# First cross attention of a two-layer decoder: the rounding of the exponentials goes from VectorE to GpSimd, and two of three copies of the transposed probabilities go from ScalarE to VectorE

## The chip, the cores and the metric

The kernel runs on one core of a Trainium2 chip. The metric is device time in microseconds (us) of one execution. The engines are named as the profile names them: PE (TensorE, with PEld for its weight loads), DVE (VectorE), ACT (ScalarE), POOL (GpSimd) and SP (SyncE). Each engine works through its own list of instructions in order; engines order themselves against one another by waiting for semaphores to reach a count.

## The reference

Six sublayers, each added to its input and normalised: a Mamba-like mixer, a first cross attention, a feed-forward, a grouped-query attention, a second cross attention and a mixture of experts. The change lies in the first cross attention:

```python
B, N, C = x.shape                       # 8, 256, 256
H, hd = (NUM_HEADS, HEAD_DIM)           # 16, 16
q = (x @ Wq + bq).reshape(1, B * N, H, hd)
kv = (cond @ Wkv + bkv).reshape(1, -1, 2, H, hd)
k, v = (kv[:, :, 0], kv[:, :, 1])
...
q = _fq_sym(q, axis=-1)
k = _fq_sym(k, axis=-1)
v = _fq_sym(v, axis=2)
attn = jnp.einsum('bhqd,bhkd->bhqk', q, k)
attn = jax.nn.softmax(attn.astype(jnp.float32), axis=-1)
attn = _fq_unsigned(attn, axis=-1)
out = jnp.einsum('bhqk,bhkd->bhqd', attn, v)
...
return out @ Wp + bp
```

All 2048 queries look at all 512 keys (8 contexts of 64) in 16 heads. `_fq_sym` rounds to 127 levels on each side; `_fq_unsigned` divides a row of probabilities by its largest value over 255 and rounds to an integer. The kernel gets these integers straight from the exponential: with the row's maximum as the bias and the logarithm of 255 added, the exponential of a score lies between 0 and 255, and rounding it gives the integer.

## The kernel before

The stages run one after the other. `xattn0_queries` handles the queries of the first cross attention in 8 batches of 256 rows, each two tiles of 128 rows. A batch has `ND` = 16 steps; a step is one tile and one pair of heads, so 128 rows by 2 heads by 512 keys. A step passes through six stations, each a semaphore:

- `score` (PE, L1168): two matmuls give the scores in `ps`, one of two PSUM buffers.
- `maxed` (DVE, L1299 and L1302): the negated row maximum over 128x1024 scores, and from it, for each head, the bias `nmax`.
- `exp` (ACT, L1246): two exponentials write `ex`, one of three SBUF buffers, in float32, and their row sums (the trace shows an extra accumulator read behind each).
- `rnd` (DVE, L1308): adds and takes away `ROUND` = 1.5 * 2**23, which rounds to an integer, and writes `pr` in bfloat16, one of two buffers.
- `turn_pr` (PE, L1177): eight 128x128 transposes into `pa`, one of two PSUM buffers in bfloat16.
- `keep` (ACT, L1253): copies `pa` to SBUF as `prT`, one of two buffers; `mix` (PE, L1189) then multiplies it with the values into `po`.

The order on each engine is written out by time slots: `slots()` counts 16 slots a turn, and a table of offsets says in which slot a station of a step stands (SCORE 15, TOP and EXP 16, ROUNDED 17, TURN and KEEP 18, MIX 19, each plus the step's number). So in one slot PE has the transposes of step n, the scores of step n+3 and the mix of step n-1; ACT has `keep` of n and `exp` of n+2; DVE has `maxed` of n+2 and `rnd` of n+1. The scores of a step wait until the exponentials of two steps ahead of it have freed their `ps` buffer.

Once a batch there is more: the query projection (`query`, PE L1141, slot 0), its scaling, absolute maximum and rounding in five parts on DVE (L1283 to L1293), two copies of the 16 rounded columns on POOL (`repeat`, L1121) and the addition of the output bias to the input rows there (`base`, L1126), the transposes of the queries with their copies on ACT (L1156, L1237), and for the batch before it the normalisation on DVE (L1312, L1315), the turn of the output with its copy on ACT (L1200, L1257), the output projection (`out`, PE L1207) and the residual addition on DVE (L1322).

Of the kernel before, what the change touches and what calls it, by code (L numbers as in the profile page):

```python
# [8 lines left out]
ALU = mybir.AluOpType  # L9
ACT = mybir.ActivationFunctionType  # L10
# [5 lines left out]
B, S = 8, 256  # L16
# [44 lines left out]
def after(eng, sem, count):  # L61

    if count > 0:
        eng.wait_ge(sem, count)
# [818 lines left out]
ROUND = 1.5 * 2.0 ** 23  # L883
# [146 lines left out]
def xattn0_queries(nc, a, r, keysT, vals, wq, wp, bq, bp):  # L1030


    with ExitStack() as ctx:
        def sb(name, shape, dt=F32):
            return ctx.enter_context(nc.sbuf_tensor("xq_" + name, shape, dt))
# [4 lines left out]
        def sem(name):  # L1040
            r.spent.append(ctx.enter_context(nc.semaphore("xq_" + name)))
            return r.spent[-1]
# [3 lines left out]
        ND = TPB * XH2  # L1046
# [12 lines left out]
        ex = [sb(f"ex{i}", [P, 2, M]) for i in range(3)]  # L1059
        pr = [sb(f"pr{i}", [P, 2, M], BF16) for i in range(2)]  # L1060
        prT = [sb(f"prT{i}", [P, 2, M], BF16) for i in range(2)]
# [4 lines left out]
        pa = [psum(f"pa{i}", [P, 2, M], BF16) for i in range(2)]  # L1066
# [11 lines left out]
        expd = sem("expd")  # L1078
        rounded = sem("rounded")
        pturned = sem("pturned")  # L1080
        pkept = sem("pkept")
        mixed = sem("mixed")
        scaled = sem("scaled")
        oturned = sem("oturned")
# [6 lines left out]
        QUERY, QUANT, QTURN = 0, (1, 2, 3, 4, 5), (9, 11)  # L1091
        SCORE, TOP, EXP, ROUNDED, TURN, KEEP, MIX = 15, 16, 16, 17, 18, 18, 19
        NORM, OTURN, OUT, ADD = 35, 36, 38, 40

        def due(turn, m, at):

            s = turn + 1 - at // SLOTS
            return s if at % SLOTS == m and 0 <= s < B else None

        def slots():  # L1100
            return [(turn, m) for turn in range(-1, B + 1) for m in range(SLOTS)]
# [11 lines left out]
        @block.gpsimd  # L1113
        def _(pool):
            pool.memset(qparts[:], 0.0).then_inc(cleared, 1)
            pool.wait_ge(cleared, 1)

            def repeat(s):
                pool.wait_ge(rounded_q, s + 1)
                for c in range(1, 3):  # L1120
                    ins = pool.tensor_copy(qparts[:, :, c * XD:(c + 1) * XD], qparts[:, :, 0:XD])  # L1121
                ins.then_inc(quantised, 1)

            def base(s):
                for u in range(TPB):
                    ins = pool.tensor_tensor(r.x[:, s * TPB + u, :], r.x[:, s * TPB + u, :], bp[:], ALU.add)  # L1126
                ins.then_inc(based, 1)

            for s in range(B):
                repeat(s)  # L1130
                base(s)

        @block.tensor
        def _(pe):
# [36 lines left out]

            def turn_pr(s, d):
                pe.wait_ge(rounded, s * ND + d + 1)
                after(pe, pkept, s * ND + d - 1)
                for par in range(2):
                    for c in range(KM):
                        mm = pe.transpose(pa[d % 2][:, par, c * P:(c + 1) * P], pr[d % 2][:, par, c * P:(c + 1) * P], r.identb[:])  # L1177
                mm.then_inc(pturned, 1)

            def mix(s, d):  # L1180
                u, h2 = divmod(d, XH2)
                pe.wait_ge(pkept, s * ND + d + 1)
                if d == 0:

                    after(pe, scaled, s)
                for par in range(2):
                    h = 2 * h2 + par
                    for c in range(KM):
                        mm = pe.matmul(po[:, u, h * XD:(h + 1) * XD], prT[d % 2][:, par, c * P:(c + 1) * P],  # L1189
                                       vals[:, c, h * XD:(h + 1) * XD], start=(c == 0), stop=(c == KM - 1))  # L1190
                mm.then_inc(mixed, 1)
# [39 lines left out]
        @block.scalar  # L1231
        def _(act):

            def qkeep(s, u):
                act.wait_ge(qturned, s * TPB + u + 1)

                act.activation(qT[s % 2][u][:].rearrange("p h k -> p (h k)"), pt[:].rearrange("p u e -> p (u e)").bitcast(BF16),  # L1237
                               ACT.Copy).then_inc(qkept, 1)

            def exp(s, d):  # L1240
                act.wait_ge(topped, s * ND + d + 1)

                after(act, rounded, s * ND + d - 2)
                for par in range(2):
                    at = 2 * d + par
                    ins = act.activation(ex[(s * ND + d) % 3][:, par, :], ps[d % 2][:, par, :], ACT.Exp, bias=nmax[s % 2][:, at:at + 1],  # L1246
                                         scale=qs[s % 2][:, at:at + 1], accum_out=tot[s % 2][:, at:at + 1])
                ins.then_inc(expd, 1)

            def keep(s, d):  # L1250
                act.wait_ge(pturned, s * ND + d + 1)
                after(act, mixed, s * ND + d - 1)
                act.activation(prT[d % 2][:], pa[d % 2][:], ACT.Copy).then_inc(pkept, 1)  # L1253

            def okeep(s):
                act.wait_ge(oturned, s + 1)
                act.activation(oT[:], pt[:], ACT.Copy).then_inc(okept, 1)  # L1257

            for turn, m in slots():
                for d in range(ND):  # L1260
                    if (s := due(turn, m, KEEP + d)) is not None:
                        keep(s, d)
                for d in range(ND):
                    if (s := due(turn, m, EXP + d)) is not None:
                        exp(s, d)
                if (s := due(turn, m, OTURN)) is not None:
                    okeep(s)
                for u in range(TPB):
                    if (s := due(turn, m, QTURN[u])) is not None:
                        qkeep(s, u)  # L1270

        @block.vector
        def _(dve):
# [28 lines left out]
                    ins = dve.tensor_scalar(nmax[s % 2][:, one:one + 1], top[:, one:one + 1], qs[s % 2][:, one:one + 1], LN255, ALU.mult, ALU.add)  # L1302
                ins.then_inc(topped, 1)

            def rnd(s, d):
                dve.wait_ge(expd, s * ND + d + 1)
                after(dve, pturned, s * ND + d - 1)
                dve.tensor_scalar(pr[d % 2][:], ex[(s * ND + d) % 3][:], ROUND, ROUND, ALU.add, ALU.subtract).then_inc(rounded, 1)  # L1308

            def normalise(s):  # L1310
                dve.wait_ge(mixed, (s + 1) * ND)
# [12 lines left out]
            for turn, m in slots():  # L1324
                for d in range(ND):
                    if (s := due(turn, m, TOP + d)) is not None:
                        maxed(s, d)
                for d in range(ND):
                    if (s := due(turn, m, ROUNDED + d)) is not None:
                        rnd(s, d)  # L1330
                if (s := due(turn, m, NORM)) is not None:
                    normalise(s)
                if (s := due(turn, m, ADD)) is not None:
                    add(s)
                for part in range(5):
                    if (s := due(turn, m, QUANT[part])) is not None:
                        quantise(s, part)
# [1828 lines left out]
```

## Time and profile before

| What | Value |
|---|---|
| median of 3 runs | 3174.79 us (3174.63 to 3174.85) |
| span of the profiled execution, first to last instruction | 3169.4 us |
| what lies around the span, by the median | 5.4 us |
| busy over the span: PE, DVE, ACT, POOL | 2515.6, 1877.0, 1637.9, 886.9 us |
| busy from 1240 to 1625 us (385 us): PE, DVE, ACT, POOL | 267.41, 311.46, 334.51, 22.97 us |

The profile gives one execution; the median comes from others, and the 5.4 us between them is taken as fixed. The stage of the change lies between about 1233 and 1629 us of the span. Shares of the whole span are averages over stages with different limits, so the last line of the table is the one that describes this stage. Instruction durations in the trace can overlap the next one on the same engine; where a rate matters, the distance between starts is read instead.

### The profile page before, as it was taken

The numbers are of one execution on the slowest core, as the hardware profiler recorded it, in microseconds if no ns is written. First come the engines' busy times: TensorE is split into PE (matmuls) and PEld (weight loads), VectorE is DVE, ScalarE is ACT, GpSimd is POOL, SyncE is SP. The second block draws the span as 40 slices with busy tenths as digits, with TensorE's granted clock in tenths as the row PEclk, the third lists the DMA queues.
The fourth block names the chain that finished last, engine by engine and source line by source line (L and its number), as shares of the span: only waits on it lengthen the run. The fifth ranks groups of instructions, "written<-read, shape, count | busy, mean of one in ns | idle before, by whom it ended". The sixth has DMA issues, their size and how long they took to land. (4 is left out here: it accounts for less than half of the span.)

```text
span 3169.4 us, 45421 instructions
## 1 busy us (share of the span) xinstructions
PE 2515.6 (79%) x12893; PEld 1567.5 (49%) x12895; DVE 1877.0 (59%) x3887; ACT 1637.9 (52%) x3615; POOL 886.9 (28%) x746
## 2 busy tenths in 40 slices
PE   4799999888999994767669568887587565888883
PEld 2466666555666663444445333332354322555552
DVE  4688888687888877888851367773322531223334
ACT  2577777566777763888951136654255300223331
POOL 0344444333444441000000200000100056444443
PEclk8999999999999996666669769898689777999997
DMA  1122121003221105700010000000100053677875
GB/s 64 54 56 32 61 61 40 8 9 92 41 57 51 41 14 178 250 1 1 1 32 0 19 1 1 1 1 1 24 1 0 1 164 117 151 160 177 175 169 126
DMA packets 127067, 192.63 MB, mean 61 GB/s; under 512 B 17552, under 2 KB 88208, under 8 KB 125584
## 3 DMA queue, kind: packets, MB, share of 16 engines
q1 hardware_dynamic: 83696, 134.71, 14.9%
q0 software_dynamic: 23616, 33.24, 5.9%
q10 hardware_dynamic: 19584, 22.57, 2.6%
q8 instruction: 87, 1.43, 0.2%
q14 instruction: 84, 0.69, 0.1%
HBM read 123.23 MB, written 67.25 MB: 60 GB/s over the span
## 5 line engine op out<-in xcount | busy, mean ns | idle before, releaser
L238 DVE SCALAR_TENSOR_TENSOR h_pre<-h_px,h_par,h_pre 128x510 f32<-128x510 f32 (+2 forms) x384 | 286.2, 745 | 131.4 <-ACT h_pre L679 111.3
L572 POOL TENSOR_TENSOR h_mix<-h_decay,cb 128x768 f32<-128x768 f32 x128 | 235.3, 1839 | 420.9 <-ACT h_decay L660 420.9
L2885 POOL DMA_INDIRECT moe_sums<-ex_y,ex_sidx x132 | 205.5, 1556 | 244.4 <-DVE ex_y L3064 220.8
L604 PE MATMUL h_px<-x_cols,h_w 128*128 128x512 f32 x512 | 246.3, 604 | 21.5 <-DMA h_d<-d_skip 21.5
L609 PE MATMUL h_pz<-x_cols,h_w 128*128 128x512 f32 x512 | 241.4, 594 | 11.6 <-DVE h_gate L718 11.5
L639 PE MATMUL h_po<-h_wo,h_h 128*128 128x256 f32 x1024 | 241.7, 380 | 3.2 <-issue 3.2
L691 ACT ACTIVATE h_xt<-h_pxt,h_sel 128x128 f32<-128x128 f32 x512 | 145.9, 367 | 147.0 <-PE h_pxt L628 147.0
L2937 PE MATMUL ex_pg<-ex_w,ex_xT 128*128 x528 | 193.5, 489 | 21.0 <-ACT ex_xT L2993 7.2
L1246 ACT ACTIVATE xq_ex<-xq_ps,xq_nmax,xq_qs 128x512 f32<-128x512 f32 x256 | 205.3, 846 | 3.3 <-DVE xq_nmax L1302 3.2
L3054 DVE COPY ex_wt<-ex_xg 128x1 f32 x132 | 20.3, 154 | 300.8 <-DMA moe_sums<-ex_y,ex_sidx 271.4
L639 PEld LDWEIGHTS h_po<-h_wo,h_h 128*128 128x128 f32 x1024 | 184.9, 190 | 23.6 <-issue 3.6
L660 ACT ACTIVATE h_decay<-h_decay,h_less 128x128 f32<-128x128 f32 x512 | 177.5, 402 | 0.0
L836 POOL TENSOR_TENSOR norm_rstd<-norm_mv,mhalf 128x4 f32<-128x4 f32 x24 | 28.5, 1187 | 497.5 <-DVE norm_mv L815 497.3
L1299 DVE TENSOR_REDUCE xq_top<-xq_ps 128x2 f32<-128x1024 f32 x128 | 156.4, 1222 | 18.7 <-PE xq_ps L1168 15.6
L609 PEld LDWEIGHTS h_pz<-x_cols,h_w 128*128 128x128 f32 x512 | 96.9, 190 | 137.7 <-issue 119.5
L2030 DVE TENSOR_REDUCE at_nmax<-at_pd 128x4 f32<-128x1024 f32 (+1 forms) x96 | 117.3, 1222 | 77.0 <-PE at_pd L1760 75.0
L1253 ACT ACTIVATE xq_prT<-xq_pa 128x1024 bf16<-128x1024 bf16 x128 | 138.8, 1084 | 40.5 <-PE xq_pa L1177 40.2
L238 DVE SCALAR_TENSOR_TENSOR b_bc_pre<-b_ps,b_bc_par,b_bc_pre 128x510 f32<-128x510 f32 (+2 forms) x192 | 138.3, 744 | 30.6 <-ACT b_bc_pre L381 20.7
L2953 PE MATMUL ex_po<-ex_wd,ex_hT 88*128 x528 | 141.9, 391 | 15.8 <-issue 13.5
L619 PE MATMUL h_py<-h_mix,h_xt 128*128 128x256 f32 x512 | 152.9, 380 | 0.3 <-DVE h_h L745 0.2
L2998 ACT ACTIVATE ex_gate<-ex_pg 128x176 f32<-128x176 f32 x132 | 41.9, 317 | 200.9 <-PE ex_pg L2937 147.3
L604 PEld LDWEIGHTS h_px<-x_cols,h_w 128*128 128x128 f32 x512 | 95.5, 192 | 89.8 <-issue 63.3
(393 smaller groups left out, 5721.9 us busy)
## 6 DMA issues: line engine op xcount, KB each, us to landing
h_cumb<-cum_rows SPq DMA_DIRECT2D x32, 1024.0 KB, 8.4
moe_tiles<-blank SPq DMA_DIRECT2D x4, 6642.0 KB, 44.1
ex_w<-moe_w SPq DMA_DIRECT2D x64, 352.0 KB
ex_xg<-moe_tiles ACTq DMA_DIRECT2D x136, 162.0 KB, 2.8
ex_wd<-moe_wd SPq DMA_DIRECT2D x64, 176.0 KB
h_w<-w_xg SPq DMA_DIRECT2D x8, 1024.0 KB, 11.1
moe_sums<-blank SPq DMA_DIRECT2D x2, 2176.0 KB, 26.7
h_wo<-w_out SPq DMA_DIRECT2D x8, 512.0 KB, 11.0
```

The source lines that it names most:

```text
L238: ins = dve.scalar_tensor_tensor(out=out[:, :, back:S], in0=src[:, :, 0:S - back], scalar=par[:, at + CK - 1 - back:at + CK - back], in1=o ...
L572: pool.tensor_tensor(mix[j % 2][:], decay[j][:], cbj, ALU.mult).then_inc(matched, 1)
L604: mm = pe.matmul(px[j % 2][:].rearrange("p u l -> p (u l)"), w_in[s.pg][:, k, j, 0, :], r.xT[:, k, s.p * 2 * S:(s.p + 1) * 2 * S], start=( ...
L609: mm = pe.matmul(pz[:], w_in[s.pg][:, k, j, 1, :], r.xT[:, k, s.p * 2 * S:(s.p + 1) * 2 * S], start=(k == 0), stop=(k == KE - 1))
L619: pe.matmul(py[:, u, :], xt[j % 2][:, u * TPB, :], mix[j % 2][:, u, 0:S], start=True, stop=False)
L639: mm = pe.matmul(po[t // TPB][:, t % TPB, :], hh[j][:, t * P:(t + 1) * P], w_out[s.pg][:, j, :], start=(j == 0 and t % TPB == 0), stop=(j ...
L660: ins = act.activation(own, own, ACT.Exp, bias=less[s.vb][:, u * TPB + b, j:j + 1])
L691: ins = act.activation(xt[j % 2][:, t, :], pxt[:, t, :], ACT.Copy, scale=sel[s.vb][:, t, 0, j:j + 1])
L1246: ins = act.activation(ex[(s * ND + d) % 3][:, par, :], ps[d % 2][:, par, :], ACT.Exp, bias=nmax[s % 2][:, at:at + 1], scale=qs[s % 2][:, ...
L1299: dve.tensor_reduce(top[:, at:at + 2], ps[d % 2][:], AX.X, ALU.max, negate=True)
L2885: pool.indirect_dma_start(out=r.sums[i % 2][:, :], out_offset=bass.IndirectOffsetOnAxis(ap=sidx[i][:, 0:1], axis=0), in_=y[i % 2][:], in_o ...
L2937: mm = pe.matmul(pgu[n][:, 0:2 * FE], xT[n][:, k, :], w[:, bass.ds(lane, 1), k, :].rearrange("p a f -> p (a f)"), start=(k == 0), stop=(k ...
```

## The change

GpSimd takes `rnd`: its list, which held only `repeat` and `base` of the eight batches, now follows the slots, with `repeat` in slot 6 and `base` in slot 14. VectorE loses `rnd` and takes `keep` of every step whose number is not divisible by three (85 of the 128 steps); ScalarE has the other 43. The semaphore `pkept` becomes two, `akept` and `vkept`, and PE waits for the one that belongs to the step. Buffers, slots of the stations and the work of PE stay.

```diff
+        REPEAT, BASE = 6, 14
+        def by_scalar(n):
+            return n % 3 == 0
+        def kept(eng, n):
+            if n >= 0:
+                if by_scalar(n):
+                    eng.wait_ge(akept, n // 3 + 1)
+                else:
+                    eng.wait_ge(vkept, n - n // 3)
...
         @block.gpsimd
-            for s in range(B):
-                repeat(s)
-                base(s)
+            def rnd(s, d):
+                pool.wait_ge(expd, s * ND + d + 1)
+                after(pool, pturned, s * ND + d - 1)
+                pool.tensor_scalar(pr[d % 2][:], ex[(s * ND + d) % 3][:], ROUND, ROUND, ALU.add, ALU.subtract).then_inc(rounded, 1)
+            for turn, m in slots():
+                for d in range(ND):
+                    if (s := due(turn, m, ROUNDED + d)) is not None:
+                        rnd(s, d)
+                if (s := due(turn, m, REPEAT)) is not None:
+                    repeat(s)
+                if (s := due(turn, m, BASE)) is not None:
+                    base(s)
...
         @block.scalar
-                    if (s := due(turn, m, KEEP + d)) is not None:
+                    if (s := due(turn, m, KEEP + d)) is not None and by_scalar(s * ND + d):
                         keep(s, d)
...
         @block.vector
-            def rnd(s, d):
-                dve.wait_ge(expd, s * ND + d + 1)
-                after(dve, pturned, s * ND + d - 1)
-                dve.tensor_scalar(pr[d % 2][:], ex[(s * ND + d) % 3][:], ROUND, ROUND, ALU.add, ALU.subtract).then_inc(rounded, 1)
+            def keep(s, d):
+                dve.wait_ge(pturned, s * ND + d + 1)
+                after(dve, mixed, s * ND + d - 1)
+                dve.tensor_copy(prT[d % 2][:], pa[d % 2][:]).then_inc(vkept, 1)
...
-                    if (s := due(turn, m, ROUNDED + d)) is not None:
-                        rnd(s, d)
+                    if (s := due(turn, m, KEEP + d)) is not None and not by_scalar(s * ND + d):
+                        keep(s, d)
```

VectorE in the middle of the first batch, before (digits behind a name are buffers; `waits` names the semaphores that the instruction waits for):

```order
L1299 TENSOR_REDUCE xq_top<-xq_ps1 128x2 [waits xq_scored]
L1302 TENSOR_SCALAR xq_nmax0<-xq_top,xq_qs0 128x1 x2
L1308 TENSOR_SCALAR xq_pr0<-xq_ex2 128x1024 [waits xq_pturned,xq_expd]
L1299 TENSOR_REDUCE xq_top<-xq_ps0 128x2 [waits xq_scored]
L1302 TENSOR_SCALAR xq_nmax0<-xq_top,xq_qs0 128x1 x2
L1308 TENSOR_SCALAR xq_pr1<-xq_ex0 128x1024 [waits xq_pturned,xq_expd]
```

and now, a step without and two with a copy:

```order
L1322 TENSOR_REDUCE xq_top<-xq_ps0 128x2 [waits xq_scored]
L1325 TENSOR_SCALAR xq_nmax0<-xq_top,xq_qs0 128x1 x2
L1322 TENSOR_REDUCE xq_top<-xq_ps1 128x2 [waits xq_scored]
L1325 TENSOR_SCALAR xq_nmax0<-xq_top,xq_qs0 128x1 x2
L1331 COPY xq_prT1<-xq_pa1 128x1024 [waits xq_mixed,xq_pturned]
L1322 TENSOR_REDUCE xq_top<-xq_ps0 128x2 [waits xq_scored]
L1325 TENSOR_SCALAR xq_nmax0<-xq_top,xq_qs0 128x1 x2
L1331 COPY xq_prT0<-xq_pa0 128x1024 [waits xq_mixed,xq_pturned]
```

Behind a maximum there stood a rounding, which waited for exponentials; now there stands nothing or a copy, which waits for PE's transposes, and the next maximum stands behind that copy.

ScalarE at the same place, before:

```order
L1253 ACTIVATE xq_prT0<-xq_pa0 128x1024 [waits xq_mixed,xq_pturned]
L1246 ACTIVATE xq_ex1,xq_tot0<-xq_ps0,xq_nmax0,xq_qs0 128x512 [waits xq_rounded,xq_topped]
L1246 ACTIVATE xq_ex1,xq_tot0<-xq_ps0,xq_nmax0,xq_qs0 128x512
L1253 ACTIVATE xq_prT1<-xq_pa1 128x1024 [waits xq_mixed,xq_pturned]
L1246 ACTIVATE xq_ex2,xq_tot0<-xq_ps1,xq_nmax0,xq_qs0 128x512 [waits xq_rounded,xq_topped]
L1246 ACTIVATE xq_ex2,xq_tot0<-xq_ps1,xq_nmax0,xq_qs0 128x512
```

and now:

```order
L1276 ACTIVATE xq_prT1<-xq_pa1 128x1024 [waits xq_mixed,xq_pturned]
L1269 ACTIVATE xq_ex2,xq_tot0<-xq_ps1,xq_nmax0,xq_qs0 128x512 [waits xq_rounded,xq_topped]
L1269 ACTIVATE xq_ex2,xq_tot0<-xq_ps1,xq_nmax0,xq_qs0 128x512
L1269 ACTIVATE xq_ex0,xq_tot0<-xq_ps0,xq_nmax0,xq_qs0 128x512 [waits xq_rounded,xq_topped]
L1269 ACTIVATE xq_ex0,xq_tot0<-xq_ps0,xq_nmax0,xq_qs0 128x512
L1269 ACTIVATE xq_ex1,xq_tot0<-xq_ps1,xq_nmax0,xq_qs0 128x512 [waits xq_rounded,xq_topped]
L1269 ACTIVATE xq_ex1,xq_tot0<-xq_ps1,xq_nmax0,xq_qs0 128x512
L1276 ACTIVATE xq_prT0<-xq_pa0 128x1024 [waits xq_mixed,xq_pturned]
```

A copy stood ahead of each pair of exponentials; now it stands ahead of every third pair.

GpSimd around the end of the first batch, now (before, it held only the copies and additions of L1121 and L1126):

```order
L1145 TENSOR_SCALAR xq_pr0<-xq_ex0 128x1024 [waits xq_pturned,xq_expd]
L1145 TENSOR_SCALAR xq_pr1<-xq_ex1 128x1024 [waits xq_pturned,xq_expd]
L1139 TENSOR_TENSOR x_rows<-x_rows,x0_bp 128x256 x2
L1145 TENSOR_SCALAR xq_pr0<-xq_ex2 128x1024 [waits xq_pturned,xq_expd]
L1145 TENSOR_SCALAR xq_pr1<-xq_ex0 128x1024 [waits xq_pturned,xq_expd]
```

The additions of `base` now stand between two roundings, once a batch, and the copies of `repeat` stand between two others in slot 6.

## Rows read from the trace of the kernel before

**Rows 1.** Windows view of the stage: length, busy us (count) of PE, PEld, DVE, ACT, POOL, then granted clock, DMA share, GB/s.
```profile
1240.00:1625.00 385.00, 267.41 (x2577) 178.20 (x2577) 311.46 (x578) 334.51 (x664) 22.97 (x32) 0.65 0.24 78
```
**Rows 2.** Timeline: first exponential, and first instruction of three batches' normalisation. Columns: start us, duration us.
```profile
1246.96 0.78 ACT L1246 ACTIVATE xq_ex<-xq_ps,xq_nmax,xq_qs 128x512 f32<-128x512 f32 x1 [1.19 <-DVE xq_nmax L1302]
...
1300.53 0.35 DVE L1312 RECIPROCAL xq_inv<-xq_tot 128x32 f32<-128x32 f32 x1
...
1539.84 0.34 DVE L1312 RECIPROCAL xq_inv<-xq_tot 128x32 f32<-128x32 f32 x1
...
1621.86 0.35 DVE L1312 RECIPROCAL xq_inv<-xq_tot 128x32 f32<-128x32 f32 x1 [2.63 <-PE xq_po L1189]
```
**Rows 3.** Timeline of ACT in one undisturbed step late in the stage.
```profile
1611.90 0.89 ACT L1246 ACTIVATE xq_ex<-xq_ps,xq_nmax,xq_qs 128x512 f32<-128x512 f32 x1
...
1613.41 1.14 ACT L1253 ACTIVATE xq_prT<-xq_pa 128x1024 bf16<-128x1024 bf16 x1
...
1614.32 0.91 ACT L1246 ACTIVATE xq_ex<-xq_ps,xq_nmax,xq_qs 128x512 f32<-128x512 f32 x1
```
**Rows 4.** Groups by line, ACT, 1250 to 1610 us: count, busy us, mean ns, idle before.
```profile
L1237 ACT ACTIVATE xq_qT<-xq_pt 128x1024 bf16<-128x1024 bf16 x14 | 15.3, 1090 | 0.0
L1257 ACT ACTIVATE xq_oT<-xq_pt 128x512 f32<-128x512 f32 x7 | 4.2, 599 | 0.0
```
**Rows 5.** Waits, 1250 to 1610 us: who waited for whom, total us, times, longest.
```profile
ACT xq_prT L1253 <- PE xq_pa L1177: 39.2, 21, 3.1
```
**Rows 6.** Timeline around the bursts of PE in one batch; in brackets the idle time ahead.
```profile
1408.83 1.02 ACT L1253 ACTIVATE xq_prT<-xq_pa 128x1024 bf16<-128x1024 bf16 x1 [1.81 <-PE xq_pa L1177]
...
1433.49 3.76 PE L1141 MATMUL xq_pt<-x_wq,x_cols 128*128 128x256 f32 x8
...
1438.14 1.02 ACT L1253 ACTIVATE xq_prT<-xq_pa 128x1024 bf16<-128x1024 bf16 x1 [3.05 <-PE xq_pa L1177]
...
1446.75 1.02 ACT L1253 ACTIVATE xq_prT<-xq_pa 128x1024 bf16<-128x1024 bf16 x1 [1.20 <-PE xq_pa L1177]
```
**Rows 7.** Timeline of DVE in one step without a wait.
```profile
1412.61 1.21 DVE L1299 TENSOR_REDUCE xq_top<-xq_ps 128x2 f32<-128x1024 f32 x1
...
1414.15 0.68 DVE L1308 TENSOR_SCALAR xq_pr<-xq_ex 128x1024 bf16<-128x1024 f32 x1
...
1414.75 1.22 DVE L1299 TENSOR_REDUCE xq_top<-xq_ps 128x2 f32<-128x1024 f32 x1
```
**Rows 8.** Timeline, stage before: DVE copies of 128x1024 bfloat16 from PSUM to SBUF.
```profile
1228.15 1.28 DVE L1022 COPY x_keysT<-xc_pk 128x1024 bf16<-128x1024 bf16 x2
...
1229.35 1.27 DVE L1022 COPY x_keysT<-xc_pv 128x1024 bf16<-128x1024 bf16 x2
```
**Rows 9.** Groups by line, DVE, 1250 to 1610 us: first and last of the nine once-a-batch groups.
```profile
L1315 DVE TENSOR_TENSOR xq_o<-xq_po,xq_inv 128x512 f32<-128x512 f32 x7 | 4.8, 691 | 0.5
...
L889 DVE TENSOR_SCALAR xq_qs<-xq_amax 128x32 f32<-128x32 f32 x7 | 1.2, 171 | 0.0
```
**Rows 10.** Groups by line, POOL, whole span: two-input and one-input forms.
```profile
L572 POOL TENSOR_TENSOR h_mix<-h_decay,cb 128x768 f32<-128x768 f32 x128 | 235.3, 1839 | 420.9 <-ACT h_decay L660 420.9
...
L1126 POOL TENSOR_TENSOR x_rows<-x_rows,x_bp 128x256 f32<-128x256 f32 x16 | 14.0, 893 | 0.0
...
L1694 POOL COPY at_kp<-at_kp 128x128 bf16<-128x128 bf16 x48 | 11.8, 293 | 36.2 <-DVE at_kp L2005 36.2
L1121 POOL COPY xq_qparts<-xq_qparts 128x512 bf16<-128x512 bf16 x16 | 9.3, 611 | 292.6 <-DVE xq_qparts L1293 292.6
```
**Rows 11.** Timeline, start of the stage: POOL and DVE side by side.
```profile
1232.78 1.80 POOL L1115 MEMSET xq_qparts<- 128x2048 bf16 x1 [29.71 <-POOLq L792]
...
1232.82 2.04 DVE L1274 TENSOR_SCALAR x_bq<-x_bq 128x512 f32<-128x512 f32 x1 [0.30 <-PEq L792]
```
**Rows 12.** The page: PE's busy share and granted clock (tenths) in 40 slices of the span.
```profile
PE   4799999888999994767669568887587565888883
...
PEclk8999999999999996666669769898689777999997
```

More of the change, by code:

```diff
@@ L1080, in xattn0_queries @@
         pturned = sem("pturned")
-        pkept = sem("pkept")
+        akept = sem("akept")
+        vkept = sem("vkept")
         mixed = sem("mixed")
@@ L1173, in turn_pr @@
                 pe.wait_ge(rounded, s * ND + d + 1)
-                after(pe, pkept, s * ND + d - 1)
+                kept(pe, s * ND + d - 2)
                 for par in range(2):
@@ L1181, in mix @@
                 u, h2 = divmod(d, XH2)
-                pe.wait_ge(pkept, s * ND + d + 1)
+                kept(pe, s * ND + d)
                 if d == 0:
@@ L1252, in keep @@
                 after(act, mixed, s * ND + d - 1)
-                act.activation(prT[d % 2][:], pa[d % 2][:], ACT.Copy).then_inc(pkept, 1)
+                act.activation(prT[d % 2][:], pa[d % 2][:], ACT.Copy).then_inc(akept, 1)
             def okeep(s):
```

## The prediction

> **What bounds the kernel now.** I first read the windows view of the stage, to see which engine is full. ScalarE is busy 334.51 of 385 us, VectorE 311.46, PE 267.41 and GpSimd 22.97, at a granted PE clock of 0.65 [rows 1]. No engine is full, so I look at the rhythm. The first instruction of a batch's normalisation comes at 1300.53 and, five batches on, at 1539.84 us [rows 2]: 47.9 us a batch of 16 steps. From the first exponential at 1246.96 to the last normalisation at 1621.86 us there are 374.9 us, which is 7.8 such batches.
>
> What fills 47.9 us? In an undisturbed step ScalarE starts the first exponential at 1611.90, the copy at 1613.41 and the next step's exponential at 1614.32 us [rows 3]: 1.51 us for the pair and 0.91 for the copy, 2.42 a step, with no gap. Sixteen of these are 38.7 us. Two query copies, of the shape of `keep` (so 0.91 each), and one of 0.60 us [rows 4] add 2.4. ScalarE therefore has 41.1 us of work a batch, and 6.8 us are gaps.
>
> The waits view names the gaps: `keep` waits for PE's transposes 39.2 us in 21 waits [rows 5], which is some three waits a batch. The timeline puts them behind bursts of PE or its waits: 3.05 us behind the query projection, which alone holds PE for 3.76 us, 1.81 us behind the output projection, and 1.20 us where the first mix waits for the normalisation [rows 6]. The three sum to 6.1 of the 6.8 us. So the stage is ScalarE's work plus three gaps a batch that PE makes.
>
> **The change part by part.** ScalarE gives up 85 of 128 copies, 10.7 a batch: 10.7 x 0.91 = 9.7 us. Its work falls from 41.1 to 31.4 us a batch, and it is no longer the bound.
>
> VectorE: a step's maximum starts at 1412.61, the rounding at 1414.15 and the next maximum at 1414.75 us [rows 7]: 1.54 us for the maximum with its biases and 0.60 for the rounding. The copy that it takes instead has a row of its own shape and kinds of memory: 128x1024 bfloat16 from PSUM, four in a row, of which two start at 1228.15 and the next two at 1229.35 us [rows 8], so 0.60 us each. The nine instructions that come once a batch, from 691 down to 171 ns [rows 9], sum to 4.7 us. Before: 16 x (1.54 + 0.60) + 4.7 = 38.9 us a batch. After: 16 x 1.54 + 10.7 x 0.60 + 4.7 = 35.7 us. VectorE becomes the fullest engine.
>
> PE does the same work: 267.41 of 385 us is 33.3 us a batch at the present clock [rows 1]. That is below 35.7, but near. The second semaphore costs it nothing by itself, since a step waits for one or the other.
>
> GpSimd: no row before shows it doing this operation, one input with two arithmetic operations, 1024 columns of float32 in and bfloat16 out. From below: its one-input copies take 293 ns for 128 columns and 611 for 512 [rows 10], 0.83 ns a column, which makes 1.04 us for 1024. From above: its two-input additions take 893 ns for 256 columns and 1839 for 768 [rows 10], 1.85 ns a column, so 2.31 us. The operation has one input, so it lies nearer the copy; I take 1.15 us, since the copy does no arithmetic. GpSimd then has 16 x 1.15 + 3.0 (two copies of 0.61, two additions of 0.89) = 21.4 us a batch and is half empty. So not its work but its delay counts: a rounding reaches PE 1.15 - 0.68 = 0.47 us later than VectorE's [rows 7].
>
> Where is that delay covered? In an undisturbed step by slack: the loop exponentials, rounding, transposes, VectorE's copy, maximum, exponentials spans three steps, and there is one maximum a step of VectorE to fill the time. It isn't covered where the pipeline restarts behind a gap, because each station there waits for the one ahead of it. I charge it in full at each of the three gaps: 3 x 0.47 = 1.4 us a batch. The gaps themselves stay, as PE's bursts and both score buffers stay: 6.8 + 1.4 = 8.2 us.
>
> One cost more: GpSimd and VectorE hinder each other. At the start of the stage VectorE's multiplication of 512 columns took 2.04 us beside a GpSimd memset of 1.80 us, and ended 0.28 us behind it [rows 11]. It reads and writes SBUF only, as two of the nine once-a-batch instructions on VectorE do in the same form (the query scales and their rounding). GpSimd is busy 21.4 of some 44 us, and half a rounding is left on average: 2 x 0.49 x 0.57 = 0.56, so about 0.5 us a batch. Maxima and copies of the steps read PSUM, and I charge them nothing; if each maximum waited, the cost would be the coupling below.
>
> The Trainium skill, "SBUF — State Buffer", section "Who interferes with whom", says that the loser of the port that the two engines share waits for the whole instruction of the winner, and counts a VectorE instruction with two SBUF inputs in as well. The row agrees that the wait lasts to the end.
>
> **Sum.** A batch: 35.7 + 8.2 = 43.9 us against 47.9, a gain of 4.0, less 0.5 for the port, 3.5. Over 7.8 batches that is 27.3 us. The 5.4 us around the span stay: 3169.4 - 27.3 = 3142.1, or 3147.5 against the median of 3174.8 us. With the rounding at 1.04 us the gaps are 7.9 and the time is 3145; at 1.36 they are 8.8 and it is 3152.
>
> **Rivals.** First, *VectorE's queue couples the chain* (slower). The copy now stands in front of the next maximum and waits for transposes, and those for GpSimd. If at each gap the copy and the maximum (0.60 + 1.54 = 2.14 us) came one after the other on the path, where ScalarE's copy ran beside the maximum before, the gaps would grow by 6.4 us: 50.3 us a batch, 2.4 more than now, 18.7 us and 3.9 for the port: 3197. For it speaks that the copy is in the same list as the maximum; against it, that the scores of the step whose maximum follows stand behind those transposes on PE anyway, so that maximum is late in either case. It decides from (4.0 - 0.5) / 3 = 1.2 us a gap.
>
> Second, *GpSimd takes twice VectorE's time*, 2 x 0.68 = 1.36 us: 3152. The Trainium skill, "GPSIMD Engine Reference", section "Performance versus the Vector engine", has VectorE about twice as fast in elementwise work; its section "Engine selection" has one-input work roughly at line rate. The copies' 0.83 ns a column [rows 10] agree with the latter.
>
> Third, *GpSimd works at its two-input rate*, 2.31 us: 3 x 1.63 = 4.9 us on the gaps, 47.4 a batch, and the port takes the rest: 3175, no change. Against it speaks the single input.
>
> Fourth, *the port costs whole roundings*: if three VectorE instructions a batch (the multiplication of the queries, with two SBUF inputs, too) each waited out 1.15 us, that is 3.4 of the 4.0 us: 3170, also no measurable change.
>
> Fifth, *the PE clock rises*, since PE is idle less. The page's slices show a granted clock near full where PE is busiest (the slices of 9 stand under 9), and 6 in the stage [rows 12]. A clock of 0.65 is the full level (2.4 GHz) in 30% of the time and the half level (1.2 GHz) in the rest; at 0.87 it would be 74%, and bursts would take 0.63 / 0.85 = 0.74 of their time. The gaps fall from 8.2 to 6.1 us, and 16 us more are gained: 3131.
>
> **How the numbers follow.** The forecast has 0.42; the rate of twice VectorE's time 0.16; the higher clock 0.15; part of the coupling, ending between 3155 and 3168, 0.03; the two-input rate 0.06; the whole port 0.04; the coupling 0.14. A run can tell 0.2%, 6.3 us. Faster by more: 0.42 + 0.16 + 0.15 + 0.03 = 0.76. Within: 0.06 + 0.04 = 0.10. Slower: 0.14. The range leaves out most of the coupling and the far side of the clock: 3118 to 3178 us, which takes in GpSimd's cost from 1.04 to 2.31 us. The forecast's own range is 3140 to 3155.
>
> **What would show it.** Right: batches of 43 to 45 us; GpSimd's rounding 1.04 to 1.36 us; VectorE's copy near 0.68 us; ScalarE waiting for VectorE's biases in most steps; three gaps a batch behind the same bursts. Wrong: batches above 47 us with VectorE idle ahead of its copies for the rounding (the coupling), a rounding above 2 us, or a granted clock far from 0.65 in the stage.

## The result and the profile after

The changed kernel takes 3287.24 us (median of 4 runs, 3283.86 to 3292.87) against 3174.82 us for the kernel before on the same chip: a ratio of 1.0358, with a 95% interval of 1.0344 to 1.0373. It is 112 us slower; 27 us faster was forecast, and the time is far outside the range.

The windows view of the stage, which now ends about 117 us later; columns as in [rows 1]:

```profile
1240.00:1745.00 505.00, 294.89 (x2584) 194.70 (x2584) 284.83 (x534) 263.77 (x579) 480.23 (x159) 0.57 0.18 58
```

GpSimd was busy 22.97 of 385 us [rows 1]; now it is busy 480.23 of 505, and every other engine waits. The timeline rows of the batches' normalisation, to be set beside [rows 2]:

```profile
1318.88 0.34 DVE L1335 RECIPROCAL xq_inv<-xq_tot 128x32 f32<-128x32 f32 x1
...
1625.10 0.34 DVE L1335 RECIPROCAL xq_inv<-xq_tot 128x32 f32<-128x32 f32 x1
...
1738.53 0.35 DVE L1335 RECIPROCAL xq_inv<-xq_tot 128x32 f32<-128x32 f32 x1 [0.47 <-PE xq_po L1212]
```

Five batches take 306.2 us, 61.2 each instead of 47.9. The cause stands in the groups by line of GpSimd, 1250 to 1720 us:

```profile
L1145 POOL TENSOR_SCALAR xq_pr<-xq_ex 128x1024 bf16<-128x1024 f32 x124 | 447.3, 3628 | 15.8 <-ACT xq_ex L1269 15.1 <-PE xq_pa L1200 0.7
L1139 POOL TENSOR_TENSOR x_rows<-x_rows,x_bp 128x256 f32<-128x256 f32 x14 | 9.9, 725 | 0.0
L1134 POOL COPY xq_qparts<-xq_qparts 128x512 bf16<-128x512 bf16 x14 | 8.1, 612 | 0.0
```

A rounding takes 3.63 us where 1.15 was taken and 2.31 was held to be the most. GpSimd's idle time ahead of it is 15.8 us in 470: it goes from one rounding to the next. In the timeline three in a row take 10.82 us, 3.61 each, and PE and ScalarE wait for them:

```profile
1485.39 10.82 POOL L1145 TENSOR_SCALAR xq_pr<-xq_ex 128x1024 bf16<-128x1024 f32 x3
...
1489.08 1.04 PE L1200 MATMUL xq_pa<-identb,xq_pr 128*128 128x128 bf16 x8 [3.08 <-POOL xq_pr L1145]
...
1495.27 1.02 ACT L1276 ACTIVATE xq_prT<-xq_pa 128x1024 bf16<-128x1024 bf16 x1 [6.19 <-PE xq_pa L1200]
```

Sixteen roundings with two copies and two additions are 16 x 3.61 + 2.7 = 60.4 us a batch, against the measured 61.2. The waits view of 1250 to 1720 us shows what [rows 5] has become: PE waits for GpSimd, and ScalarE and VectorE wait for PE.

```profile
PE xq_pa L1200 <- POOL xq_pr L1145: 186.5, 110, 3.1
ACT xq_prT L1276 <- PE xq_pa L1200: 134.6, 41, 6.2
DVE xq_prT L1331 <- PE xq_pa L1200: 117.5, 76, 3.0
```

VectorE's copy came out near the forecast. VectorE's groups by line in the same stretch:

```profile
L1331 DVE COPY xq_prT<-xq_pa 128x1024 bf16<-128x1024 bf16 x82 | 56.6, 691 | 117.5 <-PE xq_pa L1200 117.5
...
L1316 DVE TENSOR_SCALAR xq_qparts<-xq_q 128x512 bf16<-128x512 f32 x7 | 4.2, 594 | 0.0
...
L889 DVE TENSOR_SCALAR xq_qs<-xq_amax 128x32 f32<-128x32 f32 x7 | 2.6, 371 | 0.0
```

The copy takes 0.69 us, as [rows 8] had it (two in 1.28 us). The two instructions charged for the port grew by 0.2 us each on average (L889 had 171 ns [rows 9]; the rounding of the queries, L1316 now and L1293 before, had 419 ns), 0.4 us a batch in all, and that beside a GpSimd that never rests.

The average hides that most of them didn't wait at all. Of these fourteen executions nine began more than 1.3 us into a rounding, with 1.2 to 2.3 us of it left, and took their usual time; three began 0.5 us into one and took 0.4 us longer, and two began 0.8 us before the end of one and took 0.7 us longer. Two of them with the rounding beside them, from the timeline:

```profile
1378.82 3.63 POOL L1145 TENSOR_SCALAR xq_pr<-xq_ex 128x1024 bf16<-128x1024 f32 x1
...
1380.14 0.17 DVE L889 TENSOR_SCALAR xq_qs<-xq_amax 128x32 f32<-128x32 f32 x1
```

```profile
1501.49 3.63 POOL L1145 TENSOR_SCALAR xq_pr<-xq_ex 128x1024 bf16<-128x1024 f32 x1
...
1504.29 0.87 DVE L889 TENSOR_SCALAR xq_qs<-xq_amax 128x32 f32<-128x32 f32 x1
```

### The profile page after: what moved, and what is told of

The parts are those of the page before. It is cut to its first block and busy times, and to the rows that moved or that the text cites. A ratio compares the mean times of both kernels' runs of the same rounds, so it can differ in the third digit from the quotient of the medians.

```text
span 3290.9 us, 45422 instructions
## 1 busy us (share of the span) xinstructions
PE 2555.4 (78%) x12893; PEld 1592.0 (48%) x12895; DVE 1849.9 (56%) x3844; ACT 1568.2 (48%) x3530; POOL 1344.5 (41%) x874
## 5 line engine op out<-in xcount | busy, mean ns | idle before, releaser
L1145 POOL TENSOR_SCALAR xq_pr<-xq_ex 128x1024 bf16<-128x1024 f32 x128 | 461.7, 3628 | 16.0 <-ACT xq_ex L1269 15.3
L1200 PE MATMUL xq_pa<-identb,xq_pr 128*128 128x128 bf16 x1024 | 122.3, 294 | 196.5 <-POOL xq_pr L1145 196.5
L604 PE MATMUL h_px<-x_cols,h_w 128*128 128x512 f32 x512 | 246.7, 605 | 21.4 <-DMA h_d<-d_skip 21.4
L1269 ACT ACTIVATE xq_ex<-xq_ps,xq_nmax,xq_qs 128x512 f32<-128x512 f32 x256 | 196.1, 777 | 70.4 <-DVE xq_nmax L1325 70.2
L2960 PE MATMUL ex_pg<-ex_w,ex_xT 128*128 x528 | 200.3, 504 | 20.0 <-DVE ex_h L3083 6.9
L1200 PEld LDWEIGHTS xq_pa<-identb,xq_pr 128*128 128x128 bf16 x1024 | 92.6, 133 | 215.5 <-POOL xq_pr L1145 212.3
```

The costliest lines, as they stand in the source:

```text
L604: mm = pe.matmul(px[j % 2][:].rearrange("p u l -> p (u l)"), w_in[s.pg][:, k, j, 0, :], r.xT[:, k, s.p * 2 * S:(s.p + 1) * 2 * S], start=( ...
L1145: pool.tensor_scalar(pr[d % 2][:], ex[(s * ND + d) % 3][:], ROUND, ROUND, ALU.add, ALU.subtract).then_inc(rounded, 1)
L2960: mm = pe.matmul(pgu[n][:, 0:2 * FE], xT[n][:, k, :], w[:, bass.ds(lane, 1), k, :].rearrange("p a f -> p (a f)"), start=(k == 0), stop=(k ...
```

## The experiments

Each kernel ran on the same chip as the kernel before. Beside the ratio of times I give the batch, from the first to the sixth normalisation of the profiled execution, since the stages behind differ among the profiles with nothing changed in them: from the last normalisation to the end of the span there are 1547.5 us before, 1552.4 after and 1529 to 1557 in the experiments, one apart. The batch is a mean of five, and where VectorE has copies single batches differ: in the copy-alone kernel below they take 41.1 to 45.5 us, and three neighbours make 42.6 to 43.5 on average. So for small differences I also give the stage, from the first exponential to the last normalisation: 374.9 us before.

**What GpSimd charges for a rounding by itself.** The kernel before, with eight instructions a batch on tiles of their own:

```diff
+            def probe(s):
+                ops = [
+                    lambda: pool.tensor_scalar(ph[:], pf[:], ROUND, ROUND, ALU.add, ALU.subtract),
+                    lambda: pool.tensor_scalar(ph[:], pf[:], ROUND, None, ALU.add),
+                    lambda: pool.tensor_copy(ph[:], pf[:]),
...
             for s in range(B):
                 repeat(s)
                 base(s)
+                probe(s)
```

> The kernel before, with eight extra GpSimd instructions a batch on scratch tiles of their own, one after the other, while GpSimd is otherwise idle: add-and-subtract from float32 to bfloat16, add alone, copy; the same three from float32 to float32; add-and-subtract of 512 columns; add-and-subtract from bfloat16 to bfloat16. Nothing waits for them. Theory 'price' (the rounding costs 3.6 us on GpSimd by itself): the first takes 3.6 us here too, though no maximum or copy depends on it. Within it, 'two operations' expects the add alone at 1.0 to 2.0 us and the float32 pair still at 3.6; 'conversion' expects the pair from float32 to float32 at 1 to 2 us and the copy to bfloat16 well above the 1.04 us of the one-input line; 'tensor_scalar as such' expects all arithmetic forms at 3.6 and the copies at 1.04. Rival 'port' (VectorE held GpSimd up in the changed kernel): the first takes well under 3.6 us in the stretches in which VectorE doesn't round. Time of the kernel within 0.5% of 3175 us in all of them.

The instructions of the tile `pf` (least, median and greatest duration in ns):

```profile
L1136 POOL TENSOR_SCALAR xq_ph<-xq_pf x8: 3621/3622/4071, 1242.9 to 1550.6; 128x1024 bf16<-128x1024 f32 x8
L1137 POOL TENSOR_SCALAR xq_ph<-xq_pf x8: 2771/2772/2776, 1246.6 to 1554.3; 128x1024 bf16<-128x1024 f32 x8
L1138 POOL CAST xq_ph<-xq_pf x8: 1036/1036/1367, 1249.5 to 1557.1; 128x1024 bf16<-128x1024 f32 x8
L1139 POOL TENSOR_SCALAR xq_pg<-xq_pf x8: 3633/3954/3955, 1250.9 to 1558.2; 128x1024 f32<-128x1024 f32 x8
L1140 POOL TENSOR_SCALAR xq_pg<-xq_pf x8: 2771/2772/2772, 1254.6 to 1562.3; 128x1024 f32<-128x1024 f32 x8
L1141 POOL COPY xq_pg<-xq_pf x8: 1036/1036/1036, 1257.5 to 1565.1; 128x1024 f32<-128x1024 f32 x8
L1142 POOL TENSOR_SCALAR xq_ph<-xq_pf x8: 1927/2248/2252, 1258.6 to 1566.2; 128x512 bf16<-128x512 f32 x8
```

The pair takes 3.62 us where nothing depends on it, so the price is the instruction's own. The port rival falls: in the changed kernel, where VectorE no longer rounds, all 128 took 3.62 to 3.65 us too. The greater values in the list, up to 0.45 us above the least, are not explained here. Types don't matter: float32 to float32 is no cheaper, bfloat16 to bfloat16 took 3.63, and a copy with conversion costs 1.04 us, as the copy line said. Arithmetic with constants makes the price: one operation 2.77 us, two 3.62. So 'two operations' is half right: the second costs 0.85 us, but the first already costs 1.73 over the copy. The kernel took 3170.73 us in one run, beside 3163.62 to 3179.17 for the kernel before: nothing moved.

**A second price list** has other operations and copies in the same place:

```diff
+                    lambda: pool.tensor_tensor(pg[:], pf[:], pf[:], ALU.add),
+                    lambda: pool.tensor_scalar(pg[:], pf[:], 0.5, None, ALU.mult),
+                    lambda: pool.tensor_scalar(pg[:], pf[:], 0.5, None, ALU.max),
...
+                    lambda: pool.tensor_copy(pk[:], pf[:]),
+                    lambda: pool.tensor_copy(ph[:], pk[:]),
```

> The kernel before, with eight more GpSimd instructions a batch on scratch tiles, as in the first price list: a two-input addition of 1024 columns, one multiplication, one maximum, an addition of 512 columns, and the copies float32 to bytes, bytes to bfloat16, float32 to int32, int32 to bfloat16. Theory 'one arithmetic operation with a constant costs 2.77 us': multiplication and maximum at 2.77 too, 512 columns at about 1.5; the two-input addition at 2.31 by the line through its rows; copies at 1.04 whatever the types. Rival 'addition alone is dear': multiplication or maximum well below 2. Rival 'integer conversion is dear': some copies above 1.5.

```profile
L1137 POOL TENSOR_TENSOR xq_pg<-xq_pf x8: 1882/1884/1895, 1242.1 to 1551.4; 128x1024 f32<-128x1024 f32 x8
L1138 POOL TENSOR_SCALAR xq_pg<-xq_pf x8: 2798/3095/3497, 1244.1 to 1553.4; 128x1024 f32<-128x1024 f32 x8
L1139 POOL TENSOR_SCALAR xq_pg<-xq_pf x8: 2768/2769/2771, 1247.0 to 1556.5; 128x1024 f32<-128x1024 f32 x8
L1140 POOL TENSOR_SCALAR xq_pg<-xq_pf x8: 1497/1934/1937, 1249.8 to 1559.4; 128x512 f32<-128x512 f32 x8
L1141 POOL CAST xq_pk<-xq_pf x8: 1036/1036/1367, 1251.4 to 1561.4; 128x1024 uint8<-128x1024 f32 x8
L1143 POOL CAST xq_pl<-xq_pf x8: 1040/1040/1377, 1253.9 to 1564.0; 128x1024 int32<-128x1024 f32 x8
```

The maximum costs what addition costs, 2.77 us, and multiplication 2.80 at the least and 3.10 at the median. An addition of two tensors (here one tile read twice), at 1.88 us, is cheaper than the addition of a constant to one, at 2.77: the number of inputs, by which the prediction bounded the price, doesn't order these forms. It is also below the 2.31 us that the line through its own rows [rows 10] gives. Copies stay at 1.04 us into bytes and into int32. (This kernel took 3182.11 us in one run, within the 3164.85 to 3185.2 of the kernel before.)

**Only the copies move**; VectorE keeps the rounding:

```diff
 @block.vector
+                for d in range(ND):
+                    if (s := due(turn, m, ROUNDED + d)) is not None:
+                        rnd(s, d)
                 for d in range(ND):
                     if (s := due(turn, m, KEEP + d)) is not None and not by_scalar(s * ND + d):
                         keep(s, d)
```

> Only the copies move: VectorE keeps the rounding and takes 85 of the 128 copies; GpSimd as before. Theory 'price': the copies alone are no large cost. VectorE's work is 16 x 2.14 + 6.4 + 4.7 = 45.3 us a batch, over ScalarE's 41.1, so a batch is between 47.9 (the gaps shrink as far) and 52.1 (45.3 and all 6.8 of gaps): 3175 to 3208 us. Rival 'coupling' (copies in front of maxima lengthen every gap by 2.1 us): 45.3 + 6.8 + 6.4 = 58.5 us a batch, 3250 us and more.

The ratio is 0.9995 (0.998 to 1.0011) and the batch 47.6 us, just under the range expected. The coupling rival, at 58.5, falls; the copies in VectorE's queue cost nothing here but their own time. VectorE's groups by line, 1250 to 1580 us, show where the gaps went:

```profile
L1312 DVE TENSOR_REDUCE xq_top<-xq_ps 128x2 f32<-128x1024 f32 x112 | 136.4, 1218 | 3.4 <-PE xq_ps L1181 0.4
L1326 DVE TENSOR_SCALAR xq_pr<-xq_ex 128x1024 bf16<-128x1024 f32 x113 | 78.3, 693 | 2.3 <-ACT xq_ex L1259 2.1 <-issue 0.2
L1321 DVE COPY xq_prT<-xq_pa 128x1024 bf16<-128x1024 bf16 x75 | 51.3, 684 | 3.5 <-PE xq_pa L1190 3.3
```

Ahead of its maxima, roundings and copies VectorE idles 9.2 us in 330. With 45.3 us of work in a batch of 47.6 only 2.3 are left for gaps, where the prediction has 6.8: the gaps aren't a constant that adds to whichever engine is fullest.

**Only the rounding moves**; ScalarE keeps all copies (`by_scalar` is always true, and PE waits for `akept` at n + 1).

```diff
         def by_scalar(n):
-            return n % 3 == 0
+            return True
```

> Only the rounding moves to GpSimd; ScalarE keeps all copies. Theory 'price': GpSimd is the bound with 16 x 3.6 + 2.6 = 60.2 us a batch wherever the copies are, so the time is that of the changed kernel, 3270 to 3295 us, and GpSimd is busy 95% or more of the stage. Rival 'coupling': without copies in front of VectorE's maxima a good part of the 112 us comes back, 3240 us or less.

The ratio is 1.0391 (1.0374 to 1.0409) and the batch 61.8 us (1315.41 to 1624.51 us for five), against 61.2 with the copies moved too. GpSimd's rows of the tile `ex`:

```profile
L1145 POOL TENSOR_SCALAR xq_pr<-xq_ex x128: 3618/3629/3790, 1247.0 to 1736.1; 128x1024 bf16<-128x1024 f32 x128
```

The whole loss sits in the rounding.

**The changed kernel with a copy in place of the rounding**, which leaves out the rounding to integers:

```diff
-                pool.tensor_scalar(pr[d % 2][:], ex[(s * ND + d) % 3][:], ROUND, ROUND, ALU.add, ALU.subtract).then_inc(rounded, 1)
+                pool.tensor_copy(pr[d % 2][:], ex[(s * ND + d) % 3][:]).then_inc(rounded, 1)
```

> The changed kernel with GpSimd's rounding replaced by a plain copy from float32 to bfloat16: the probabilities are not rounded to integers, everything else stays. If that copy takes about 1.04 us (the one-input line), it sets the rest of the prediction to the test. Theory 'price' (only this one price was wrong): 43.5 us a batch, 3145 us, with 3140 to 3155 around it; VectorE is the fullest engine. Rival 'coupling': 3175 us or more in spite of the cheap instruction. If the copy takes over 2 us, neither is decided.

The ratio is 0.9892 (0.9875 to 0.9908), 34 us faster; the prediction had 30 for a price of 1.04 us. The rows of GpSimd (tile `ex`) and of the first and sixth normalisation:

```profile
L1145 POOL CAST xq_pr<-xq_ex x128: 1035/1042/1045, 1248.1 to 1580.9; 128x1024 bf16<-128x1024 f32 x128
```

```profile
1293.74 0.34 DVE L1335 RECIPROCAL xq_inv<-xq_tot 128x32 f32<-128x32 f32 x1
...
1511.27 0.34 DVE L1335 RECIPROCAL xq_inv<-xq_tot 128x32 f32<-128x32 f32 x1
```

The batch is 43.5 us, where VectorE's 35.7, the gaps of 6.8 and three delays of 0.36 make 43.6, and with the 0.5 for the port 44.1. One instruction was exchanged, and a loss of 112 us became a gain of 34: that the price of the rounding made the loss is shown. That the sum comes out to a tenth is partly luck, since single batches differ by 4.4 us. The waits view of these five batches shows VectorE's gaps:

```profile
DVE xq_prT L1331 <- PE xq_pa L1200: 17.7, 10, 3.1
...
DVE xq_top L1322 <- PE xq_ps L1191: 12.8, 25, 1.9
```

Ten waits ahead of copies, two a batch, make 3.5 us a batch; the other 2.6 lie in 25 short waits for scores, which are no restart behind a burst as the prediction had it. The size of the gaps held here, and only part of what they are made of.

**Two copies on GpSimd in place of the rounding**, by way of bytes, put the price in between:

```diff
+                pool.tensor_copy(pw[d % 2][:], ex[(s * ND + d) % 3][:]).then_inc(whole, 1)
+                pool.wait_ge(whole, s * ND + d + 1)
+                pool.tensor_copy(pr[d % 2][:], pw[d % 2][:]).then_inc(rounded, 1)
```

> The changed kernel with GpSimd's rounding made of two copies, float32 to unsigned bytes and bytes to bfloat16, the second waiting for the first; nothing is left out. At 1.04 us each and some 0.05 between, a rounding takes 2.1 us and GpSimd has 16 x 2.1 + 2.6 = 36.2 us a batch, no more than VectorE's 35.7. The prediction's own formula (the delay counts three times a batch): 35.7 + 6.8 + 3 x 1.42 - so 46.8 us a batch, ratio 0.997 to 0.999. Rival 'loop' (the delay counts in every third step, since exponentials, rounding, transposes, VectorE's copy, maximum, exponentials close a loop of 1.65 + 2.1 + 1.05 + 0.6 + 1.67 = 7.1 us over three steps, 2.36 each, 37.8 a batch against VectorE's 31.0 without the once-a-batch work): 49 to 51 us a batch, 1.003 to 1.008.

The ratio is 0.9991 (0.9972 to 1.001) and the batch 48.3 us (1300.97 to 1542.24 us for five). The formula has 46.8, the loop 49 to 51: neither is met. The two copies take 1.04 and 1.05 us and GpSimd has slack, so it is the delay that costs. From the copy alone to here it is 1.1 us longer and the batch 4.7: the delay counts four to five times a batch, not three (some five over the whole stage, which grows from 337.8 to 382.8 us).

**Only the addition on GpSimd**, 2.77 us a rounding:

```diff
-                pool.tensor_scalar(pr[d % 2][:], ex[(s * ND + d) % 3][:], ROUND, ROUND, ALU.add, ALU.subtract).then_inc(rounded, 1)
+                pool.tensor_scalar(pr[d % 2][:], ex[(s * ND + d) % 3][:], ROUND, None, ALU.add).then_inc(rounded, 1)
```

> The changed kernel with only the addition of the rounding constant on GpSimd (the subtraction is left out, so the probabilities are wrong numbers of the same type). A rounding takes 2.77 us by the first price list. Theory 'GpSimd's work alone is the bound from here on': 16 x 2.77 + 2.6 = 46.9 us a batch, as the changed kernel stood within 1 us of 16 x 3.61 + 2.6; ratio 0.997 to 1.000. Rival 'its delay counts too, as long as it is not the bound by far': 50 to 54 us a batch, 1.005 to 1.016.

The batch is 52.5 us (1309.84 to 1572.16 us for five): the rival holds. GpSimd has 47 us of work and still waits:

```profile
L1145 POOL TENSOR_SCALAR xq_pr<-xq_ex 128x1024 bf16<-128x1024 f32 x98 | 269.9, 2770 | 42.1 <-ACT xq_ex L1269 40.1 <-PE xq_pa L1200 1.7
```

That is its group in 1250 to 1570 us, with 42.1 us idle. The timeline shows what it waits for:

```profile
1433.64 8.23 POOL L1145 TENSOR_SCALAR xq_pr<-xq_ex 128x1024 bf16<-128x1024 f32 x3 [0.60 <-ACT xq_ex L1269]
...
1439.20 1.03 PE L1200 MATMUL xq_pa<-identb,xq_pr 128*128 128x128 bf16 x8 [0.85 <-POOL xq_pr L1145]
...
1440.27 1.02 ACT L1276 ACTIVATE xq_prT<-xq_pa 128x1024 bf16<-128x1024 bf16 x1 [2.38 <-PE xq_pa L1200]
...
1441.19 0.77 ACT L1269 ACTIVATE xq_ex<-xq_ps,xq_nmax,xq_qs 128x512 f32<-128x512 f32 x1
...
1442.89 2.77 POOL L1145 TENSOR_SCALAR xq_pr<-xq_ex 128x1024 bf16<-128x1024 f32 x1 [1.02 <-ACT xq_ex L1269]
```

The second of the three roundings ends at about 1439.1 us; its transposes, the copy of them that ScalarE has kept, and the exponentials that stand behind this copy in ScalarE's list take until 1442.9. The third rounding fills only 2.77 of these 3.8 us. In the five batches 4.6 of GpSimd's 6.1 us of waiting a batch lie ahead of such steps, every third. So the loop that costs here runs mostly through ScalarE's remaining copies rather than through VectorE's copy and maximum; a run with this price and no copy on ScalarE, which would settle it, was not made. The ratio of times, 1.0282 (1.0254 to 1.0309), can't be used for this: the stages behind took 1592.3 us, 45 more than before, since with the wrong probabilities the mixture of experts had more to do (592 matmuls into its tile `ex_pg` where the kernel before has 528).

**The exponentials as bytes.** If only arithmetic is dear, the integers can come from a conversion. ScalarE makes it on output, and GpSimd then only copies:

```diff
-        ex = [sb(f"ex{i}", [P, 2, M]) for i in range(3)]
+        ex = [sb(f"ex{i}", [P, 2, M], mybir.dt.uint8) for i in range(3)]
...
-                pool.tensor_scalar(pr[d % 2][:], ex[(s * ND + d) % 3][:], ROUND, ROUND, ALU.add, ALU.subtract).then_inc(rounded, 1)
+                pool.tensor_copy(pr[d % 2][:], ex[(s * ND + d) % 3][:]).then_inc(rounded, 1)
```

> The changed kernel with the exponentials written by ScalarE as unsigned bytes, so that the conversion on output makes the integers, and GpSimd only copying bytes to bfloat16. Nothing is left out. Theory 'price': a copy without arithmetic takes 1.04 us whatever its types, the batch is again 43 to 44 us, and the ratio to the kernel before that of the cast alone, 0.987 to 0.991. Rival 'conversion': bytes make the exponentials or the copy dearer; at a copy of 2 us or exponentials of 0.9 us each the gain is gone (0.997 to 1.003).

The ratio is 0.9834 (0.9809 to 0.9859), below the 0.987 to 0.991 expected: 3118.76 us against 3173.64. The rows of the tile `ex`:

```profile
L1269 ACT ACTIVATE xq_ex<-xq_ps,xq_nmax,xq_qs x256: 766/777/826, 1246.2 to 1579.8; 128x512 uint8<-128x512 f32 x128
...
L1145 POOL CAST xq_pr<-xq_ex x128: 1036/1042/1046, 1247.9 to 1580.8; 128x1024 bf16<-128x1024 uint8 x128
```

Bytes cost ScalarE nothing (777 ns, as in the changed kernel), and the batch is again 43.5 us. The stage is 37 us shorter (337.9 against 374.9 from first exponential to last normalisation); of the other 18 us between the medians the profiled execution shows 4 behind the stage, 1543.3 us against 1547.5; the rest stays open. Bytes hold integers; whether each is the nearest one, as the addition and subtraction give it, no run here shows.

**Bytes, with other shares of the copies.** First every second copy for each, then all for ScalarE:

```diff
-            return n % 3 == 0
+            return n % 2 == 0
```

> As the byte exponentials, but ScalarE and VectorE take every second copy each. VectorE's work is 24.6 + 8 x 0.6 + 4.7 = 34.1 us a batch (from 35.7), ScalarE's 24.2 + 8 x 0.91 + 2.4 = 33.9 (from 31.4). Theory 'work of the fullest engine plus gaps': the batch falls by 1.6 us, the ratio to the kernel before from 0.983 to about 0.979. Rival 'gaps only': the stage hangs on PE's bursts and on the loop, not on VectorE's work; a batch stays within 1 us of 43.5, and the ratio within 0.003 of 0.983.

The ratio is 0.9828 (0.9803 to 0.9852), not to be told from the thirds; the batch falls to 42.4 us (1294.62 to 1506.41 us for five). That is 1.2 of the 1.6 us forecast, but the choice of the batches alone moves such means by up to 0.9 us. Over the whole stage it is 334.4 against 337.9 us, 0.4 a batch. The rival, which allowed 1 us, fits that better, so it is not shown that VectorE's work sets the batch.

> As the byte exponentials, but ScalarE keeps all 128 copies, so that only the rounding has left VectorE. ScalarE's work is again 41.1 us a batch. Theory 'work of the fullest engine plus gaps': 41.1 + 6.8 and three times the 0.36 us by which the copy comes later, 49.0 us a batch, ratio 1.002 to 1.004; the whole gain of the byte exponentials then needs the moved copies. Rival 'rounding alone pays' (a freer VectorE shortens the gaps): 46 us or less a batch, ratio 0.990 or less.

With all copies on ScalarE (`by_scalar` is always true) the ratio is 0.9954 (0.9937 to 0.9971) and the batch 46.3 us (1300.65 to 1532.01 us for five). It lies between the two theories: ScalarE's 41.1 us and 5.2 of gaps, not 6.8 to 7.9. A freer VectorE shortens the gaps, and two thirds of the byte version's gain need the moved copies (the stage is 13 us shorter than before here, and 37 with them moved).

## Why the prediction was wrong

*What bounds the kernel now* held in part. With the copies off ScalarE and a cheap instruction on GpSimd the batch fell by 4.4 us, where the sum with the copy's price has 3.8, or 4.3 without the port. But ScalarE's work and three gaps weren't all: with ScalarE's work unchanged and only VectorE freed it fell by 1.6 us (46.3), and with the copies moved and VectorE filled by 0.2 (47.6).

*The price of GpSimd's rounding* is the step that failed. "From above" was a line through two-input additions, 2.31 us, and "the operation has one input, so it lies nearer the copy" chose 1.15. It took 3.63, far above the upper bound, and a rounding above 2 us was one of the prediction's own signs of being wrong. The bound rested on the thought that the number of inputs sets GpSimd's pace. The price lists show copies on the line of the copies (1.04 us), while an operation with a constant costs 2.77 us and a second one 0.85 more, and that an addition of two tensors is cheaper than one with a constant. Rows for another operation were no upper bound. Why an operation with a constant costs so much stays open. The Trainium skill, "GPSIMD Engine Reference", section "Engine selection", has one-input work roughly at line rate: the copies agree, the arithmetic doesn't. The Trainium skill, "GPSIMD Engine Reference", section "Performance versus the Vector engine", has VectorE about twice as fast in elementwise work, which was the rival at 1.36 us: here 3.63 against 0.68 us is 5.3 times.

From that price the rest follows. GpSimd "half empty" at 21.4 us a batch became full at 60.4, and the stage grew from 374.9 to 492.7 us, 117.8 of the 121.5 us by which the span grew. The prediction's own upper price should have warned: at 2.31 us GpSimd has 16 x 2.31 + 3.0 = 40.0 us of work, more than VectorE's 35.7, yet the third rival kept VectorE as the fullest engine.

*The gaps stay, and the delay counts three times* met the size at the copy's price (43.5 measured, 43.6 worked out), though only part of those gaps are the three restarts, and they don't stay: 2.3 us with the copies alone moved, 5.2 with only the rounding off VectorE and cheap. Above that price it was too small: 48.3 us at a price of 2.1 us, where the formula has 46.8, and 52.5 at 2.77, where it has 48.8. The delay was said to be covered by slack outside the three gaps, in a loop through VectorE's copy and maximum. The timeline at 2.77 us has another loop, through ScalarE's remaining copy and the exponentials behind it, in every third step, and there the delay isn't covered. At 2.1 us the time was that of before, so to gain anything GpSimd's rounding would have had to stay under about 2.1 us, and not under 2.31.

*The port* was sized at 0.5 us a batch, and that 0.4 was measured is chance. Half of what is left of a rounding, the prediction's own rule, makes 2 x 0.95 x 1.8 = 3.4 us a batch at the price and share that came; most of the instructions charged took their usual time in the middle of a rounding, so the rule that they wait for its end is not borne out. Beside the cheap copies the two grew by 0.02 us (L1316 took 417 ns, L889 194), not 0.5, and the multiplication of the queries with two SBUF inputs, which the fourth rival counted in, took 0.68 us in the changed kernel as before. *The coupling*, the rival that carried the slower side, did not show with the copies alone (47.6 us a batch) or with a cheap instruction on GpSimd (43.5). The slower side came by a price that none of the five rivals had.

*The clock* fell instead of rising in the changed kernel (0.57 in the stage against 0.65), with PE busy 58% of it against 69; in the copy-alone kernel it was 0.69 from 1240 to 1580 us. The fifth rival's 0.87 was met in neither.

## What to carry to other kernels

Before work is moved to an engine, its price there is to be measured with the very operation and the very operands; another operation's rows were no upper bound here, and an idle engine of the kernel before ran a price list with no cost that could be measured. When arithmetic is dear on an engine and copies are not, look for a conversion that does the arithmetic: here ScalarE's output as bytes made integers in no more time. An engine with slack in work can still cost by its delay: at 2.77 us GpSimd had 47 us of work in a batch of 52.5, and to find where, follow one of its waits back through the lists of the other engines.

## What the runs showed of the hardware

- GpSimd, 128x1024: any copy or conversion tried 1.04 us at the least (bytes to bfloat16 1.42 at the median in the price list, 1.04 in the kernel), addition of two tensors (one tile read twice) 1.88, addition or maximum with a constant 2.77, multiplication by one 2.80 at the least, addition and subtraction of constants 3.62; 512 columns of the pair took 1.93 us at the least, of one addition 1.50.
- ScalarE writes unsigned bytes from an exponential in the time of float32: 777 ns for 128x512 at the median in both.
- In the changed kernel, beside a GpSimd rounding of 3.62 us, a VectorE instruction of 0.17 or 0.42 us from SBUF to SBUF took 0.4 to 0.7 us longer in five of fourteen cases, begun 0.5 us behind its start or 0.8 us before its end; the nine begun between 1.3 and 2.4 us into it took their usual time.
- With VectorE's rounding gone, GpSimd's additions of `base` fell from 893 ns [rows 10] to 725; they took 950 in the kernel in which only the copies move.
